# Last 64 gate and last 64 up columns of a SwiGLU block laid side by side as one block of 128

### What is the reference?

```python
def ffn(x, w1, w2, w3):
    return jax.nn.silu(x @ w1) * (x @ w3) @ w2
h = x + attention(layernorm(x, ln1_g, ln1_b), wq, wk, wv, wo)
out = h + ffn(layernorm(h, ln2_g, ln2_b), w1, w2, w3)
```

### What does the change do?

The 64 remaining gate columns and the 64 remaining up columns become one block of 128 weight columns, the last of `w1`; `w3` has 640 columns. In block 5 TensorE makes 6 matmuls in place of 12: gate in PSUM partitions 0 to 63, up in partitions 64 to 127. ScalarE takes tanh of partitions 0 to 63 and copies the others to partitions 0 to 63 of a new tile, `last_up`. VectorE's two operations of that block work on 64 partitions, the second reads `last_up` in SBUF and not PSUM, and the last matmul of each down-projection sum reads 64 rows.

```diff
--- before.py
+++ after.py
@@ -34,7 +34,7 @@
 SCALE = HD ** -0.5
 WINDOW = 128
 EPS = 1e-5
-HID, HIDP = 704, 768
+HID, HIDP, HIDF = 704, 768, 640
 KH = HIDP // P
 NE, TOPK, EH = 8, 2, 1024
 CAP = TOPK * ((NTOK + NE - 1) // NE)
@@ -764,13 +764,14 @@
     pr.prefix = name
     with ExitStack() as ctx:
         sb = lambda n, s, d=F32: pr.sb(n, s, d, ctx)
-        w1, w3, w2 = sb("w1", [P, KD, HIDP]), sb("w3", [P, KD, HIDP]), sb("w2", [P, KH, D])
+        w1, w3, w2 = sb("w1", [P, KD, HIDP]), sb("w3", [P, KD, HIDF]), sb("w2", [P, KH, D])
         gain = sb("gain", [P, 2, D])
         z = sb("z", [P, TPS, D])
-        w1_parts, w3_parts = sb("w1_parts", [P, 2, KD, HIDP], F32R), sb("w3_parts", [P, 2, KD, HIDP], F32R)
+        w1_parts, w3_parts = sb("w1_parts", [P, 2, KD, HIDP], F32R), sb("w3_parts", [P, 2, KD, HIDF], F32R)
         zT = sb("zT", [P, 2, KD, SEQ], F32R)
         th = sb("th", [P, 2, SEQ])
         act_gate = sb("act_gate", [P, 2, SEQ])
+        last_up = sb("last_up", [P // 2, SEQ])
         hidT = sb("hidT", [P, KH, SEQ])
         x_rows = sb("x_rows", [P, 2, TPS, D])
         rt = Routing(pr, name + "r_", ctx, cst, dram, acc, scattered, h_res)
@@ -782,6 +783,7 @@
         up_done, tanh_ready, gate_ready, hid_ready = (pr.sem("up_done"), pr.sem("tanh_ready"), pr.sem("gate_ready"),
                                                       pr.sem("hid_ready"))
         down_done, down_read, added = pr.sem("down_done"), pr.sem("down_read"), pr.sem("added")
+        last_ready = pr.sem("last_ready")
         x_in = [pr.sem("x_in0"), pr.sem("x_in1")]
 
         statistics(pr, name + "s_", h_res, stats,
@@ -863,8 +865,14 @@
 
                             if m >= 2:
                                 act.wait_ge(gate_ready, b * KH + m - 1)
-                            act.activation(th[:, m % 2, :], psum[:, 2 + 2 * (m % 2), :], ACT.Tanh,
-                                           scale=0.5).then_inc(tanh_ready, 1)
+                            if m < KH - 1:
+                                act.activation(th[:, m % 2, :], psum[:, 2 + 2 * (m % 2), :], ACT.Tanh,
+                                               scale=0.5).then_inc(tanh_ready, 1)
+                            else:
+                                act.activation(th[0:P // 2, m % 2, :], psum[0:P // 2, 2 + 2 * (m % 2), :], ACT.Tanh,
+                                               scale=0.5).then_inc(tanh_ready, 1)
+                                act.activation(last_up[:], psum[P // 2:P, 2 + 2 * (m % 2), :], ACT.Copy
+                                               ).then_inc(last_ready, 1)
                             if routed(it, c):
                                 if m == 1:
                                     rt.copy_turned(act, b - 1, 0, bank0)
@@ -921,13 +929,16 @@
                             dve.wait_ge(tanh_ready, b * KH + m + 1)
                             if m >= 2:
                                 dve.wait_ge(hid_ready, b * KH + m - 1)
-                            dve.scalar_tensor_tensor(out=act_gate[:, m % 2, :], in0=th[:, m % 2, :], scalar=1.0,
-                                                     in1=psum[:, 2 + 2 * (m % 2), :], op0=ALU.add,
+                            rows = slice(0, P if m < KH - 1 else P // 2)
+                            up = psum[:, 3 + 2 * (m % 2), :] if m < KH - 1 else last_up[:]
+                            dve.scalar_tensor_tensor(out=act_gate[rows, m % 2, :], in0=th[rows, m % 2, :], scalar=1.0,
+                                                     in1=psum[rows, 2 + 2 * (m % 2), :], op0=ALU.add,
                                                      op1=ALU.mult).then_inc(gate_ready, 1)
+                            if m == KH - 1:
+                                dve.wait_ge(last_ready, b + 1)
                             dve.wait_ge(gate_ready, b * KH + m + 1)
-                            dve.scalar_tensor_tensor(out=hidT[:, m, :], in0=act_gate[:, m % 2, :], scalar=0.5,
-                                                     in1=psum[:, 3 + 2 * (m % 2), :], op0=ALU.mult,
-                                                     op1=ALU.mult).then_inc(hid_ready, 1)
+                            dve.scalar_tensor_tensor(out=hidT[rows, m, :], in0=act_gate[rows, m % 2, :], scalar=0.5,
+                                                     in1=up, op0=ALU.mult, op1=ALU.mult).then_inc(hid_ready, 1)
                         if more or c == 0:
                             turned(b + 1)
                         dve.wait_ge(x_in[c], it * 16 + 16)
@@ -977,7 +988,7 @@
                         for m in range(KH):
                             if m >= 2:
                                 pe.wait_ge(hid_ready, b * KH + m - 1)
-                            for n, parts in enumerate((w1_parts, w3_parts)):
+                            for n, parts in enumerate((w1_parts, w3_parts) if m < KH - 1 else (w1_parts,)):
                                 for k in range(KD):
                                     for w_part, z_part in SPLIT_PRODUCTS:
                                         ins = pe.matmul(psum[:, 2 + 2 * (m % 2) + n, :],
@@ -1001,8 +1012,9 @@
                         pe.wait_ge(hid_ready, b * KH + KH)
                         for i in range(TPS):
                             for k in range(KH):
+                                rows = slice(0, P if k < KH - 1 else P // 2)
                                 ins = pe.matmul(psum[:, 6 + i // 2, (i % 2) * D:(i % 2 + 1) * D],
-                                                hidT[:, k, i * P:(i + 1) * P], w2[:, k, :],
+                                                hidT[rows, k, i * P:(i + 1) * P], w2[rows, k, :],
                                                 start=(k == 0), stop=(k == KH - 1))
                             if i % 2:
                                 ins.then_inc(down_done, 1)
@@ -1865,7 +1877,8 @@
         "a_qk": by_rows(np.concatenate([wq, wq[:, swap], wk, wk[:, swap]], 1), KD),
         "a_v": by_rows(i["attn_a_wv"], KD), "a_o": by_rows(i["attn_a_wo"], KD),
         "ln1": both(i["attn_a_ln1_g"], i["attn_a_ln1_b"]), "ln2": both(i["attn_a_ln2_g"], i["attn_a_ln2_b"]),
-        "w1": by_rows(padded(i["attn_a_w1"], (D, HIDP)), KD), "w3": by_rows(padded(i["attn_a_w3"], (D, HIDP)), KD),
+        "w1": by_rows(np.concatenate([i["attn_a_w1"], i["attn_a_w3"][:, HIDF:]], 1), KD),
+        "w3": by_rows(i["attn_a_w3"][:, :HIDF], KD),
         "w2": by_rows(padded(i["attn_a_w2"], (HIDP, D)), KH),
         "b_qk": by_rows(np.concatenate([i["attn_b_w_q"].T, i["attn_b_w_k"].T], 1), KD),
         "b_v": by_rows(i["attn_b_w_v"].T, KD), "b_o": by_rows(i["attn_b_w_o"].T, KD),
```

### Where does the old version spend its time?

The page is one execution under the profiler, slowest core; times in us unless marked ns, Lnnn a source line. Parts: engine busy times, 40 slices in busy tenths (PEclk is TensorE's granted clock), DMA queues, the critical chain, the costliest instruction groups (busy, mean ns, idle before and its releaser), DMA issues. The chain is left out here.

```text
span 2861.5 us, 36241 instructions
## 1 busy us (share of the span) xinstructions
PE 2220.2 (78%) x11872; PEld 1431.8 (50%) x11872; DVE 1611.1 (56%) x3462; ACT 936.1 (33%) x1256; POOL 654.7 (23%) x584
## 2 busy tenths in 40 slices
PE   1568788788788883999993578888888933599997
PEld 0234444445476772888882223323333223488886
DVE  6555655555355553555554677677777424455553
ACT  0012222223411110445551024444445611355443
POOL 2110000000123333444443000000000016354543
PEclk9879999999899996999996769999999965799999
DMA  4544442244121111234323724442424051143422
GB/s 133 77 62 62 68 65 46 46 59 57 56 86 40 44 38 49 59 78 101 64 25 88 113 31 62 62 65 46 64 42 51 1 150 30 56 104 68 104 30 27
DMA packets 164903, 179.67 MB, mean 63 GB/s; under 512 B 36079, under 2 KB 156047, under 8 KB 160529
## 3 DMA queue, kind: packets, MB, share of 16 engines
q1 hardware_dynamic: 134544, 148.06, 25.6%
q0 software_dynamic: 30208, 29.73, 7.0%
HBM read 120.50 MB, written 61.21 MB: 64 GB/s over the span
## 5 line engine op out<-in xcount | busy, mean ns | idle before, releaser
L560 DVE TENSOR_REDUCE b_row_max<-banks 128x1 f32<-128x512 f32 x512 | 331.2, 686 | 99.5 <-PE banks L672 89.3
L481 ACT ACTIVATE b_probs<-banks 128x1024 f32<-128x1024 f32 x256 | 255.3, 1024 | 310.6 <-PE banks L706 307.9
L557 DVE TENSOR_REDUCE a_row_max<-banks 128x2 f32<-128x512 f32 (+1 forms) x256 | 155.8, 622 | 180.4 <-PE banks L667 171.8
L481 ACT ACTIVATE a_probs<-banks 128x1024 f32<-128x1024 f32 x128 | 129.8, 1024 | 362.4 <-PE banks L700 362.1
L672 PE MATMUL banks<-b_k_stack,b_q_stack 96*128 96x512 bf16 x512 | 196.3, 413 | 57.4 <-DVE b_row_max L560 50.6
L1284 PE MATMUL banks<-n_rowsT,n_fc_parts 128*128 128x512 f32 x768 | 182.8, 394 | 2.1 <-DVE n_rowsT L1184 2.1
L1284 PE MATMUL banks<-m_rowsT,m_fc_parts 128*128 128x512 f32 x768 | 182.3, 393 | 2.1 <-DVE m_rowsT L1184 2.1
L1204 DVE TENSOR_TENSOR n_hid_parts<-n_hidT,n_hid_parts 128x512 fp32r<-128x512 f32 x128 | 88.7, 693 | 166.2 <-ACT n_hid_parts L1166 166.1
L1204 DVE TENSOR_TENSOR m_hid_parts<-m_hidT,m_hid_parts 128x512 fp32r<-128x512 f32 x128 | 88.7, 693 | 165.6 <-ACT m_hid_parts L1166 165.6
L636 PE MATMUL banks<-a_zT,a_wqk 128*128 128x512 f32 x256 | 142.7, 648 | 50.0 <-DVE a_rows L531 36.1
L1299 PE MATMUL banks<-n_hid_parts,n_fc_parts 128*128 128x512 f32 x768 | 178.3, 391 | 0.0
(11 more groups left out here) (242 smaller groups left out, 3966.3 us busy)
## 6 DMA issues: line engine op xcount, KB each, us to landing
m_fc<-in_fc SPq DMA_DIRECT2D x16, 1024.0 KB, 7.6
n_fc<-in_fc SPq DMA_DIRECT2D x16, 1024.0 KB, 7.2
qk_parts<-a_parts SPq DMA_DIRECT2D x32, 384.0 KB, 2.5
a_q_stack<-qk_parts SPq DMA_DIRECT2D x96, 128.0 KB, 7.3
a_k_stack<-qk_parts SPq DMA_DIRECT2D x96, 128.0 KB, 11.0
qk_parts<-b_parts SPq DMA_DIRECT2D x32, 384.0 KB, 2.5
b_q_stack<-qk_parts SPq DMA_DIRECT2D x96, 128.0 KB, 4.9
b_k_stack<-qk_parts SPq DMA_DIRECT2D x96, 128.0 KB, 8.1
```

The costliest lines, as they stand in the source:

```text
L481: act.activation(probs[:, r % 2, s, :], psum[:, 2 + 2 * (n % 2):4 + 2 * (n % 2), :].rearrange("p a c -> p (a c)"), ACT.Exp, scale=SCALE).t ...
L557: ins = dve.tensor_reduce(row_max[:, i, h:h + 2], scores, AX.X, ALU.max)
L560: ins = dve.tensor_reduce(row_max[:, i, h:h + 1], psum[:, k % 2, :], AX.X, ALU.max)
```

### How fast was the old version?

| | before |
|---|---|
| median of 3 runs | 2866.43 us |
| the profiled execution: its own time, and its span | 2863.29 us, 2861.5 us |
| PE, DVE, ACT, POOL busy over the span | 78%, 56%, 33%, 23% |
| the feed-forward's up and gate matmuls (L983) | x576, 149.5 us busy, from 792.5 to 1076.0 us |
| its down projection (L1004) | x384, 88.4 us busy |
| PE busy in 904 to 940 us of the span, and the granted clock there | 30.62 of 36 us, 0.86 |
| the same in 940 to 976 us | 30.49 of 36 us, 1.00 |

### What was predicted before the run?

In seven sequences VectorE's chain through `rt.place` to `hidT` was taken to bound the down projection's start, TensorE only in the first. Terms: -1.5 - 0.45 + 2 = 0, so 2866 us, between 2857 and 2874 us.

### Did it help?

The kernel now needs 0.66% more time.

The change makes the kernel slower. Seven runs of it have a median of 2880.72 us (2876.87 to 2897.01), seven of the kernel before 2860.89 us (2858.09 to 2871.41); the ratio is 1.0066, with a 95% interval of 1.0047 to 1.0085. By the medians that is 20 us.

The account below looks back on a forecast made before the run.

Parts of the forecast that it names:

- Off the path: Block 5, seven of eight sequences: six fewer matmuls (about 1.5 us each sequence) save nothing, since VectorE is in `rt.place`.
- ScalarE's extra copy: Block 5: the copy, about 0.6 us, ends inside VectorE's place and costs nothing.
- The savings in the first sequence: First sequence, no routing between its blocks: the down projection closely follows the last matmul, so 1.5 us is saved.
- the shorter splitting of `w3`: Before the first block: two operations of 1.346 us get shorter by a sixth, saving 0.45 us.
- The clock: Down projections after 1.5 us more TensorE idle time: one or two more slow stretches, costing about 2 us.
- the strongest way to the other side: All seven later down projections turn slow, 12 us against 2 us saved, about 2876 us; slower by over 0.3%: chance 0.12.

### Why was the prediction wrong?

The forecast was 2866 us, no change, between 2857 and 2874 us. The change measured 2880.72 us against 2860.89 us before, 0.66% slower. The main cause is TensorE's clock: with the matmuls taken away TensorE waits longer ahead of seven down projections, and all seven then start at 1.2 GHz, where two ran partly on it before.

**Off the path: right.** The prediction said that in seven of the eight sequences the six matmuls taken away lie off the path, since VectorE is in the routing's `rt.place` when block 5's tanh is ready. So it was: from the routing's count matmul, ahead of block 5, to the start of the down projection it took 6.03 us before and 6.08 us after in the second sequence, and 6.61 and 6.69 us in the fourth; nothing was won there. It also said that ScalarE's extra copy costs nothing, and that shows too: with the copy kept, all rows at 128 and TensorE's work ahead of the down projection filled up again, the kernel measured 0.9990 of the time before.

**The savings in the first sequence: right in kind.** In the first sequence, which has no routing between its blocks, 1.5 us were forecast. Its six blocks took 16.57 us in place of 19.12 us; in the other profiles they took 16.95 and 18.08 us with six matmuls less, 18.75 and 19.48 us with all 72, so the 2.55 us are not those six matmuls alone. The 0.45 us for the shorter splitting of `w3` bought nothing: VectorE's four operations went from 5.15 to 4.61 us, but in the kernel before it waited 1.02 us for ScalarE behind them anyway.

**The clock: the step that failed.** The prediction said "With 1.5 us more idle time I expect one or two more such slow stretches, about 2 us". In fact all seven later down projections now start at 1.2 GHz. With the change's longer wait and all rows of the down projection kept at 128 they took 13.25 to 13.67 us against 10.63 us at full clock, each more than the 1.7 us that a slow one lost before, and all eight took 16.1 us more than before. That this comes from the longer wait is shown by adding six matmuls a sequence whose results nobody reads to that same kernel: the feed-forward went from 314.1 us to 297.4 us (before: 297.35 us) and the kernel from 1.0054 to 0.9990 of the time before, while the path through VectorE stayed as it was. The granted clock over a whole run, in the median of all timed ones, rose from 0.891 to 0.900 with them (before: 0.899).

The rows of the kernel before could have warned more strongly. There TensorE already went 2.1 to 3.0 us without any instruction ahead of seven down projections, and two of the seven ran partly on the low clock; in six of them transposes of 1.0 us stood directly behind block 5. After the change block 5 ends 1.4 us earlier, the transposes can't follow at once (they wait 1.0 us for VectorE to free their bank), and 2.4 to 2.9 us of idle time follow; from the last gate or up matmul to the down projection it is 4.4 to 5.0 us where it was 3.0 to 3.5 us. In the last sequence, which has no transposes there, the idle time went from 2.96 to 4.39 us in one piece, and its down projection too now starts on the low clock. What happened two times in seven before now happened seven times in seven. The prediction named this mechanism as the strongest way to the other side (every one of the seven slow, at 1.7 us each, 12 us in all) and gave being slower by over 0.3% a chance of 0.12; with 128 rows it measured 2.6 to 3.0 us each.

The Trainium skill, "TensorE: Matmul & The Clock Gate", section "Part 1: The HAM clock gate (the "warmup" mystery)", says that "the default state is throttled, and activity releases the throttle". The trace of the change agrees: in the wait ahead of its third down projection the clock read 1.00 from 888 to 889 us, 0.80 over the next microsecond and 0.50 after it. It came back some 9 us into that down projection, which had begun at 890.43 us.

**A cost not seen at all.** The prediction gave the 64-row matmuls no term. Each passage between 128 and 64 rows (a 64-row matmul behind one of 128 rows, or the reverse) costs 0.195 us: a down projection at full clock took 12.00 us with seven passages inside it, 11.41 us with four of them, 10.63 us with none. That is 11 us over the eight. But of the kernel's 20 us it is the smaller part: with the 64-row matmuls alone the kernel took 1.0008 (0.9984 to 1.0032) of the time before, and taking them out of the change left it at 1.0054. In the profile with the 64-row matmuls alone, less time was lost to the low clock elsewhere (1.6 us in place of 7.9 us in the matmuls of block 2); why isn't shown, and the two costs don't simply add.

The Trainium skill says in the same page, "TensorE: Matmul & The Clock Gate", section "LDWEIGHTS (loading the stationary operand)", that a weight load goes by its columns, and that a 32-row load takes as long as one of 128 rows. The trace agrees on the load itself (means of 188 ns for the 64-row and 195 ns for the 128-row loads, in the kernel with only those matmuls shortened); the cost here lies in the pauses of 0.33 us around it.

### What carries over to other kernels?

Work taken off an engine that waits anyway buys nothing, and on TensorE it can cost: look at the granted clock of what runs after the wait, and at how often the low clock already follows the same wait before the change. Here it was two times in seven, and 1.4 us more without gate or up matmuls made it every time. The loss each time can also be larger than those seen before: here 2.6 to 3.0 us with 128 rows throughout, and not 1.7 us. Keep the number of rows the same from one matmul to the next, or put the odd ones side by side: here a down projection at full clock took 10.63 us with all matmuls at 128 rows (those of the last block padded with zeros), 12.00 us with those of the last block cut to 64 rows, and 11.41 us with them cut and put side by side by twos.

### What did the runs show of the hardware that was not expected?

- Matmuls whose results nobody reads, 6 in each of 8 sequences, made the kernel about 0.6% faster (1.0054 to 0.9990): without them none of the seven later down projections began at 2.4 GHz, with them four ran at it throughout (10.63 us).
- A passage between 128-row and 64-row fp32 matmuls costs 0.195 us (four: 0.78 us; seven: 1.37 us). It shows as 0.33 us pauses of the weight loads ahead of the first load of the new form, while the 48 loads of one form ran without a pause.
- In the kernel after, the low clock once held for about 9 us of continuous matmuls (890 to 899 us, one down projection of 16.53 us); the six others on the low clock lost 1.5 to 2.7 us beyond their 12.00 us. With 128 rows throughout none was above 13.67 us; what holds it longer isn't shown.
